# Two rounds of transposes and layer norm inside the last LSTM slots, and a last stage in six parts

## The diff under test

The eight groups of rounds 0 and 1 are transposed inside turns of the last LSTM slots, into banks of the other stream (`EARLY`, `early_bank`), and ScalarE copies each group unnormalised into `x1` (`raw_group`). VectorE takes their statistics from SBUF in those turns, and both engines normalise in place; the roots of the two rounds stand behind turn (1, FIRST_P4 + 5) and behind the last turn. Round 0's aggregation and W1 products use other banks and another order (`first_round`). The input products of a step wait for their gates bank by bank. Some late parts of the hidden-state split and the early sums of the second half move to other turns. In the last stage round 0 is split in two halves too, VectorE scales groups 11, 13 and 15 instead of 15 alone, and of the second batch norm's groups one moves from VectorE to ScalarE and two from ScalarE to GpSimd.

```diff
...
+
+EARLY_ROUNDS = 2
+EARLY = {(1, FIRST_P4 + 4): (0, 1), (0, FIRST_P4 + 6): (2,), (1, FIRST_P4 + 5): (3,),
+         (0, FIRST_P4 + 7): (4,), (1, FIRST_P4 + 6): (5,), (1, FIRST_P4 + 7): (6, 7)}
+
...
+
+
+def early_bank(s, k, c):
+
+    return 1 + c if (s, k) == (1, NSTEP - 1) else 4 * (1 - s) + c
+
+
+def turn_before(s, k):
+
+    return (1, k - 2) if s == 0 else (0, min(k + 1, NSTEP - 1))
+
+
+def early_before(s, k):
+
+    last = EARLY.get(turn_before(s, k), ()) if (s, k) != (1, NSTEP - 1) else ()
+    return max(last) + 1 if last else 0
...
+        LAST_LN = ((0, range(2)), (0, range(2, Q)), (1, range(Q)), (2, range(Q)), (3, range(2)), (3, range(2, Q)))
+        DVE_LAST = (11, 13, 15)
 
...
-        BN2_DVE, BN2_ACT = range(3), range(3, 2 * Q)
+            n = r * Q + q
...
+        BN2_DVE, BN2_ACT = (0, 2), (1, 3, 4, 5)
 
...
+        def unscaled(r, q, k):
+
+            return x1[:, (r * Q + q) * GB + k, :] if r < EARLY_ROUNDS else bank[q][:, k * P:(k + 1) * P]
+
+        def agg_bank(r, q):
+            return bank[q if r == 0 else 4 + q]
+
+        def w1_bank(r, q, h):
+            return bank[((4, 6, 0, 6) if r == 0 else (4, 6, 6, 4))[q] + h]
...
+            for n in range(6, G):
...
+            def to_nat(n, b):
+                for k in range(GB):
+                    last = nc.tensor.transpose(bank[b][:, k * P:(k + 1) * P], column(x_res, n * GB + k), ident[:, :])
+                last.then_inc(res_t_done, 1)
+
             def window_step(s, k):
...
+                if early_before(s, k):
+                    pe.wait_ge(raw_out, early_before(s, k))
                 hi, lo = (windows(x, p, half, i, j) for x in (h_hi, h_lo))
                 for c, gate in enumerate(gates_of(j)):
+                    if k:
+                        pe.wait_ge(w.gate_read, min(gates_before(s, k - 1) + c + 1, gates_before(s, k)))
                     last = split_products(wb(bank[4 * s + c], p), ihw(p), gate, hi, lo, True, j == 0)
                     if j == 0:
                         last.then_inc(w.gate_done, 1)
+                for c, n in enumerate(EARLY.get((s, k), ())):
+                    of, ko = turn_before(s, k)
+                    if n == 0:
+                        sums_ready(pe, 0)
+                    pe.wait_ge(win[of].gate_read, min(gates_before(of, ko) + early_bank(s, k, c) % 4 + 1,
+                                                      gates_before(of, ko + 1)))
+                    to_nat(n, early_bank(s, k, c))
...
                     pe.wait_ge(w.h_hi, splits_before(s, k))
                     for c, gate in enumerate(ALL_GATES):
...
             for s, k in turns():
-                if (s, k) == (1, NSTEP - 1):
-                    pe.wait_ge(win[0].gate_read, gates_before(0, NSTEP))
-                    sums_ready(pe, 0)
-                    for q in range(Q):
-                        to_nat(0, q)
                 window_step(s, k)
 
             def aggregate(r, q):
                 pe.wait_ge(*x1_ready(r, q))
-                if r:
+                if r == 0:
+                    pe.wait_ge(raw_out, min(EARLY_ROUNDS * Q, 6 + q))
+                    pe.wait_ge(win[0].gate_read, gates_before(0, NSTEP))
+                elif r == 1:
+                    pe.wait_ge(w1_read, q + 1 if q < 2 else HC * 3 + q - 1)
+                else:
                     pe.wait_ge(w1_read, r * (HC * Q) + HC * (q // 2 * 2 - Q) + q % 2 + 1)
-                else:
-                    pe.wait_ge(win[1].gate_read, gates_before(1, NSTEP))
                 for k in range(GB):
-                    last = nc.tensor.matmul(bank[4 + q][:, k * P:(k + 1) * P], x1[:, (r * Q + q) * GB + k, :],
+                    last = nc.tensor.matmul(agg_bank(r, q)[:, k * P:(k + 1) * P], x1[:, (r * Q + q) * GB + k, :],
                                             ahatT[:, :], start=True, stop=True)
...
-                if q < 2:
-                    pe.wait_ge(agg_ready, r * Q + (Q if q else 1))
+                if r == 0:
+                    pe.wait_ge(agg_ready, q + 1)
+                    pe.wait_ge(win[1].gate_read, gates_before(1, NSTEP))
+                elif q < 2:
+                    pe.wait_ge(agg_ready, r * Q + (Q if q else 2))
                 elif q == 3 and not alone:
                     pe.wait_ge(agg_ready, r * Q + (Q + 2))
                 for h in range(HC):
-                    if q in (0, 2) or alone:
+                    if r == 0:
+                        if q == 3:
+                            pe.wait_ge(w1_read, HC + h + 1)
+                    elif q in (0, 2) or alone:
                         before = 0 if q == 3 else q - 1
-                        need = r * (HC * Q) + HC * before + h + 1
-                        if need > 0:
-                            pe.wait_ge(w1_read, need)
-                    nc.tensor.matmul(bank[(4 if q in (0, 3) else 6) + h][:, :], w1T[:, h, :], aggT[:, q, :],
+                        pe.wait_ge(w1_read, r * (HC * Q) + HC * before + h + 1)
+                    nc.tensor.matmul(w1_bank(r, q, h)[:, :], w1T[:, h, :], aggT[:, q, :],
                                      start=True, stop=True).then_inc(w1_done, 1)
...
+            def first_round():
+                aggregate(0, 0)
+                aggregate(0, 1)
+                first_product(0, 0)
+                first_product(0, 1)
+                aggregate(0, 2)
+                aggregate(0, 3)
+                first_product(0, 2)
+                first_product(0, 3)
...
-                        pe.wait_ge(*x1_ready(r, q))
...
+                        if r == 1 and q < 2:
+                            pe.wait_ge(w1_read, HC * 2 + q + 1)
+                        elif r == 1:
+                            pe.wait_ge(agg_ready, q + 1)
+                        else:
+                            pe.wait_ge(*x1_ready(r, q))
+                        if r == 1 and q == 0:
+                            sums_ready(pe, 1)
+                        to_nat((r + 1) * Q + q, q)
...
-            for r in range(ITERS):
+            first_round()
+            for r in range(1, ITERS):
                 norm_round(r)
...
+            def raw_group(n, b):
+                act.wait_ge(res_t_done, n + 1)
+                nc.scalar.activation(x1[:, batches(n), :].rearrange("p b d -> p (b d)"), bank[b][:, :],
+                                     ACT.Copy).then_inc(raw_out, 1)
 
...
                     c = q * GB + k
                     last = nc.scalar.activation(
-                        x1[:, r * Q * GB + c, :], bank[q][:, k * P:(k + 1) * P], ACT.Identity,
-                        bias=lnsm[:, 0, 7, c:c + 1], scale=lnsm[:, 0, 4, c:c + 1])
+                        x1[:, r * Q * GB + c, :], unscaled(r, q, k), ACT.Identity,
+                        bias=lnsm[:, r % 2, 7, c:c + 1], scale=lnsm[:, r % 2, 4, c:c + 1])
                 last.then_inc(x1_act, 1)
+
+            for s, k in turns():
+                window_gates(s, k)
+                if (s, k) == (1, NSTEP - 2):
+                    normalise(0, 1)
+                elif (s, k) == (1, NSTEP - 1):
+                    agg_out(0, 0)
+                    agg_out(0, 1)
+                window_tanh(s, k)
+                if (s, k) == (1, NSTEP - 2):
+                    normalise(0, 2)
+                for step in EARLY:
+                    if turn_before(*step) == (s, k) and step != (1, NSTEP - 1) or (
+                            (s, k) == (1, NSTEP - 2) and step == (1, NSTEP - 1)):
+                        for c, n in enumerate(EARLY[step]):
+                            raw_group(n, early_bank(*step, c))
+                if (s, k) == (1, FIRST_P4 + 5):
+                    ln_root(0, ln_var, ln_sd)
+
+            ln_root(1, ln_var, ln_sd, 1)
+            w1_out(0, 0)
+            agg_out(0, 2)
+            w1_out(0, 1)
+            agg_out(0, 3)
+            w1_out(0, 2)
+            normalise(1, 1)
+            w1_out(0, 3)
+            normalise(1, 2)
 
             def norm_round(r):
                 agg_out(r, 0)
-                if r:
+                if r > 1:
                     normalise(r, 2)
                 agg_out(r, 1)
-                if r:
+                if r > 1:
...
-            ln_root(0, ln_var, ln_sd)
-            normalise(0, 1)
-            normalise(0, 2)
-            for r in range(ITERS):
+            for r in range(1, ITERS):
                 norm_round(r)
             for q in (2, 3):
                 w1_out(ITERS - 1, q)
...
+            def ln_factors(st, half, sd_sem, ready, count):
+                msum, dif, ssq, t, r, v, sd, nm = (lnsm[:, half, k, :] for k in range(8))
                 dve.wait_ge(sd_sem, count)
                 newton(st, v, sd, r, t)
-                st.then(V.scalar_tensor_tensor(out=nm, in0=msum, scalar=-0.5, in1=r, op0=ALU.mult,
-                                               op1=ALU.mult))
-                st.settle()
...
+            def raw_stats(*groups):
+                for n in groups:
+                    dve.wait_ge(raw_out, n + 1)
```

(197 more changed lines are left out.)

21 lines of the change are left out of this document (10 added, 11 removed).

## What the kernel has to compute

```python
def gnn0(x):                                   # L0_gnn
    h = relu(adj @ (x @ Wg0 + bg0))
    h = relu(adj @ (h @ Wg1 + bg1))
    for p in 1, 2, 3, 4:                       # window sizes
        nw = 128 // p
        wins = h[:, :nw * p].reshape(64 * nw, p, 128)
        last = lstm_last(Wih[p-1], Whh[p-1], bih[p-1], bhh[p-1], wins)   # last hidden state
        h[:, arange(nw) * p + p - 1] = last
    return h

def gnn1(x):                                   # L1_gnn
    A_hat = D**-0.5 * (adj + I) * D**-0.5      # D from row and column sums
    h = relu(batchnorm((A_hat @ x) @ W1.T + b1))
    return batchnorm(h @ W2.T + b2)

x = layernorm(x + gnn0(x))
x = layernorm(x + gnn1(x))
```

## The kernel as it stood

| | before |
|---|---|
| time, median of 3 runs | 442.4 us (441.5 to 443.03) |
| profiled execution, its own time | 442.41 us |
| its span, first to last instruction | 440.6 us |
| TensorE busy (weight loads) | 413.8 us, 94% (330.5 us) |
| VectorE, ScalarE busy | 330.7 us, 75%; 294.6 us, 67% |
| mean granted TensorE clock | 0.984 |
| chain that ended last | PE 77%, DVE 12%, ACT 9% |

### Its profile

One profiled execution on the slowest core, in us unless ns is written; L12 is line 12 of the kernel. 1 busy time (PEld: TensorE's weight loads), 2 busy tenths in 40 slices (PEclk: granted clock), 3 DMA queues, 4 the chain that ended last, 5 costly groups with the idle time before them and its releaser, 6 DMA issues.

```text
span 440.6 us, 5699 instructions
## 1 busy us (share of the span) xinstructions
PE 413.8 (94%) x2082; PEld 330.5 (75%) x2082; DVE 330.7 (75%) x704; ACT 294.6 (67%) x536; POOL 20.8 (5%) x30
## 2 busy tenths in 40 slices
PE   8999999997999999999999999999289999899893
PEld 8998999975787788989888888888276655344662
DVE  4577777767778778686866887787848886688975
ACT  1466666677767767676766557655459987793476
POOL 2820000000000000000000000000000000000600
PEclk9999999999999999999999999999779999999998
DMA  8220200008000000000000000000000000000045
GB/s 317 103 97 1 97 2 0 1 16 366 0 0 2 1 0 1 0 1 0 1 1 0 2 0 0 1 0 2 0 0 0 3 0 1 0 0 0 2 167 214
DMA packets 5642, 15.44 MB, mean 35 GB/s; under 512 B 752, under 2 KB 752, under 8 KB 5232
## 3 DMA queue, kind: packets, MB, share of 16 engines
q1 hardware_dynamic: 5472, 14.83, 8.9%
q10 hardware_dynamic: 144, 0.26, 0.2%
HBM read 10.90 MB, written 4.19 MB: 34 GB/s over the span
## 4 chain that ended last, share of the span: by engine, by line
PE 77%; DVE 12%; ACT 9%; issue 1%; DMA 1%; ACTq 0%; DVEq 0%
PE bank L349 16%; PE bank L350 16%; PE bank L353 16%; PE bank L357 10%; PE bank L521 6%; PE bank L475 6%; PE bank L460 3%; PE bank L441 2%; ACT x L692 1%; PE bank L507 1%; PE bank L537 1%; DVE cell L764 1%; DVE lnst L1005 1%; DVE hT L769 1%; ACT gi L549 1%; ACT gg L564 1%
## 5 line engine op out<-in xcount | busy, mean ns | idle before, releaser
L349 PE MATMUL bank<-h_hi,lw_lo 128*128 128x512 f32 (+1 forms) x182 | 71.2, 391 | 3.2 <-ACT go L549 3.0
L350 PE MATMUL bank<-h_hi,lw_hi 128*128 128x512 f32 (+1 forms) x182 | 70.6, 388 | 0.0
L353 PE MATMUL bank<-h_lo,lw_hi 128*128 128x512 f32 (+1 forms) x182 | 70.6, 388 | 0.0
L606 ACT ACTIVATE gg<-cell 128x512 f32<-128x512 f32 (+1 forms) x50 | 30.7, 613 | 47.8 <-DVE cell L836 35.5
L549 ACT ACTIVATE gi<-bank,lbias 128x512 f32<-128x512 f32 (+1 forms) x66 | 44.1, 668 | 7.9 <-PE bank L353 6.3
L350 PE MATMUL bank<-hs_hi,lw_hi 128*128 128x512 f32 (+1 forms) x128 | 48.9, 382 | 0.0
L349 PE MATMUL bank<-hs_hi,lw_lo 128*128 128x512 f32 (+1 forms) x128 | 48.9, 382 | 0.0
L353 PE MATMUL bank<-hs_lo,lw_hi 128*128 128x512 f32 (+1 forms) x128 | 48.7, 380 | 0.0
L549 ACT ACTIVATE go<-bank,lbias 128x512 f32<-128x512 f32 (+1 forms) x66 | 44.5, 674 | 0.0
L549 ACT ACTIVATE gg<-bank,lbias 128x512 f32<-128x512 f32 (+1 forms) x66 | 44.3, 671 | 0.0
L349 PEld LDWEIGHTS bank<-h_hi,lw_lo 128*128 128x128 f32 x182 | 34.2, 188 | 12.1 <-ACT go L549 3.2
(11 more groups left out here) (121 smaller groups left out, 755.3 us busy)
## 6 DMA issues: line engine op xcount, KB each, us to landing
x_res<-xs_dram SPq DMA_DIRECT2D x2, 2048.0 KB, 9.4
out_dram<-x SPq DMA_DIRECT2D x16, 256.0 KB, 2.0
xt_in<-xT_dram SPq DMA_DIRECT2D x15, 256.0 KB, 3.6
lw_raw<-lw_dram SPq DMA_DIRECT2D x1, 1536.0 KB, 8.5
mats<-mats_dram SPq DMA_DIRECT2D x1, 384.0 KB, 5.0
xt_in<-xT_dram ACTq DMA_DIRECT2D x1, 256.0 KB, 3.8
mats<-mats_dram SPq DMA_DIRECT2D x1, 256.0 KB, 3.6
lw_raw<-lw_dram SPq DMA_DIRECT2D x1, 256.0 KB, 5.2
```

The costliest lines, as they stand in the source:

```text
L349: nc.tensor.matmul(out, lw_lo[:, wk, cols], hi, start=start, stop=False)
L350: nc.tensor.matmul(out, lw_hi[:, wk, cols], hi, start=False, stop=False)
L353: return nc.tensor.matmul(out, lw_hi[:, wk, cols], lo, start=False, stop=stop)
L606: nc.scalar.activation(gg[:, s, 0:n], cell[:, s, 0:n], ACT.Tanh).then_inc(w.tanh_ready, 1)
```

## Measured

Run time went down by 1.8%.

The changed kernel takes 434.43 us (median of 4 runs, 433.91 to 434.64), the kernel before 442.6 us (median of 4, 441.5 to 443.03): a ratio of 0.982, 95% interval 0.980 to 0.984, 8.2 us off. The forecast was 433.5 us, range 429 to 438. The profiled execution took 434.64 us and spans 432.7 us, against 442.41 and 440.6 us.

A forecast was written before the change was run, and what follows sets the result against it. TensorE was taken to bound the kernel up to about 302 us, then idle 8.3 us. From 442.4 us, 6.5 us net (12.2 us off, added terms back) and 2.4 us in the last stage gave 433.5 us, range 429 to 438.

The forecast's parts named there:

- the last stage: Last stage: TensorE's 1.66 us wait for the first scaled groups goes, VectorE's extra scaling gives 0.7 us; 2.4 us off.
- TensorE's closed gap: Between last LSTM product and aggregation: TensorE proceeds directly, as rounds 0 and 1 are prepared earlier; 8.3 us of idling off.
- The clock: Behind the idle time: about 2.1 us off the 4.9 us stretch that ran at a granted clock of 0.57.
- What comes off the path: LSTM end and norm rounds: 8.3 us idling, about 2.1 us slow clock, 1.8 us of transposes; 12.2 us off.
- round 1's transposes: Full norm rounds: four groups at 0.44 us leave them for the LSTM slots, 1.8 us off.
- What is added: LSTM slots and first round: about 2.7 us of transposes, plus three judged terms of about 1 us each.
- 2.7 us of transposes: LSTM slots: six of the eight transposed groups fall where TensorE has no slack, adding about 2.7 us.
- 1 us of latency at the last two turns: Last two LSTM turns, which belong to one stream: about 1 us more exposed latency, a judgement.
- 1 us of waits on VectorE: LSTM slots: VectorE takes 32 statistics with 0.9 us spare in 6, adding about 1 us of waits, a judgement.
- 1 us of new waits in the first round: First norm round: about 1 us of new waits added, a judgement.
- the rival by which the kernel would have become slower: Mid-LSTM: two 1.28 us table loads; eight loaded turns each growing 1.8 us further gives near 448 us; slower: chance 0.04.
- VectorE's two more scale groups: Last stage: VectorE takes two more scale groups from ScalarE, 0.7 us off.

## Review

### Why the prediction was right, and which of its terms were not

The time was forecast as 433.5 us and is 434.4 us, against 442.6 us before. That it is only 0.9 us off is luck, as two errors cancel: the LSTM slots and norm rounds give 9.4 us instead of 6.5 us, and the last stage, forecast to give 2.4 us, takes 1.5 us more in the trace. The main mechanism, TensorE's closed gap, was right.

- **Main cause: TensorE no longer stands idle between the last LSTM product and the norm rounds.** Layer norm of round 0 is ready by then. TensorE's idle time from the last LSTM product to the last W1 product falls from 10.3 to 1.9 us. When the first aggregation of the changed kernel was held until the last turn was over, with all the early work still in place, 6.3 us of idling and 5.6 us at the lower clock level came back, the stretch up to the last W1 product grew by 8.7 us, and the kernel took 442.7 us, where the kernel before took 441.9 us beside it: all of the gain was lost. So it isn't the relief of ScalarE in the rounds (48.4 to 42.3 us busy) that gives it.
- **The clock.** Forecast: 2.1 us, since behind 8.3 us of idling the granted clock was 0.57 over 4.9 us. With products of zeros in that idle time, and nothing else changed, the kernel before took 439.8 us instead of 442.5 us, and its last W1 product ended 2.1 us earlier (1.9 us, counted from the end of the gap). This term was right within the noise; it is about a quarter of the gain.
- **What comes off the path** was put at 12.2 us (idling, clock, round 1's transposes) and measured 12.8 us. Right.
- **What is added** was put at 5.7 us: 4.7 us in the LSTM slots (2.7 us of transposes, 1 us of latency at the last two turns, 1 us of waits on VectorE) and 1 us of new waits in the first round. The first round has no new wait: up to the last W1 product TensorE waits 1.6 and 0.3 us, as it did before. In the slots, from the first early transpose on, 5.3 us came: 2.6 us more of busy time, and two waits, 1.0 us for the last turn's hidden state, as forecast, and 1.7 us not for VectorE but for ScalarE's first unnormalised copies. The 2.6 us look like the forecast 2.7 us of transposes, but the sixteen single transposes of round 0 had stood ahead of the last turn's products before too, so that the sixteen new ones account for some 1.8 us at the price of round 1's; the rest is not assigned.
- **The largest miss in these stages** is a gain that the sum left out: before any early work starts, the same 1483 matmul records already end 1.9 us sooner (279.7 for 281.6 us). TensorE's waits there for ScalarE's gates and for VectorE's hidden state fell from 3.3 to 1.5 us. It goes with the waits for gates bank by bank, the one change to TensorE's waits in that part, and all five traces of kernels built on the changed one show the 1.5 us, the one built on the kernel before the 3.4 us; no run undid it alone, so the cause stays a reading of the traces. With it the LSTM slots grew by 3.4 us, and 9.4 us instead of 6.5 us came off: 1.9 us by this gain, 1.0 us by the missing waits of the first round, while what came off and what was added, each 0.6 us above its forecast, cancel.
- **The table loads** of the root in the middle of the LSTM, the rival by which the kernel would have become slower, are there (two of 1.28 us), and ScalarE is 2.7 us later at the next gate. With them taken away the kernel took 433.9 us, 8.0 us below the kernel before beside it, which is no more than the changed kernel gains, and in its trace the LSTM ended 0.7 us earlier. The two streams had the slack for the rest: without the loads ScalarE waits 2.0 instead of 0.9 us for the next cell.
- **The last stage** is the step that failed. The forecast took away TensorE's wait of 1.66 us, as the first part is half as long. Counted in the same way it is still 1.4 us (by its product 1.2 us, where it was 1.5 us), because VectorE's variance and factor of the short part now both fall into GpSimd's time, which two further groups had made longer (8.0 for 6.6 us): five steps take 0.59 to 0.72 us each that take 0.17 us otherwise. With GpSimd's work left out these steps took 0.17 us, the wait went, and the kernel took 432.4 us, 10.1 us below the kernel before; the last scaled group then ended 27.3 us behind the factors, 1.0 us sooner than before the change (where two of the variance's steps, 0.47 and 0.64 us, stood beside GpSimd too; that stage was not run without GpSimd, so how much of the 1.0 us is the shorter part is open). The collision costs 2.4 us in the trace and 1.9 us in the time. VectorE stays late from there on: behind the last product, the last scaled group ends 4.5 us later before and 5.9 us later after. How much of this the two further groups cause was not run either; by its 6.6 us of before GpSimd would end at 407.0 us, an estimate, and of the five slow steps only the last would clearly be spared.
- **VectorE's two more scale groups** were put at 0.7 us, for the work that they take from ScalarE. No run gave them back to ScalarE alone, so this term is not measured by itself; the stage as a whole shows nothing of it. What they cost VectorE matters little: with both cut to 4 of 128 columns the kernel took 434.3 us, the time unchanged within the noise. VectorE's wait for ScalarE's root grew from 0.57 to 1.09 us and took up what the first saved; the second gave 0.5 us in the trace.
- **Open:** with the old last stage put back the trace is 1.5 us shorter up to the last scaled group, and it is the trace of the fastest of four runs; the four times lie between 432.8 and 435.3 us, so whether the kernel would be 1.5 us faster with it was not settled. It is not slower by the 2.4 us that the forecast gave the new stage.

### What to carry to other kernels

Look whether preparation that stands between two stages fits inside the turns of the stage ahead, even on a busy engine: here 5.3 us added there took off 12.8 us behind it, of which some 2 us were the clock that TensorE kept by not idling. Look also at how long a product waits for a buffer as a whole: waiting bank by bank went with 1.9 us here, which the forecast had at nothing. Cutting a reduction into smaller parts brings its short dependent steps forward, and what else runs at that moment must be looked at: steps of 0.17 us became 0.6 to 0.7 us beside GpSimd, which ate what the shorter part saved. And when an operation is taken off a late engine, look whether the next thing that engine does waits for another's queue: here that wait grew by the 0.5 us saved.

### What the runs showed of the hardware

- VectorE steps on 128x8 elements with two SBUF inputs take 0.17 us alone, and five of six take 0.59 to 0.72 us while GpSimd runs 0.80 us operations on 128x512; the reciprocal, with one input, takes 0.18 us in both. The Trainium skill, GPSIMD Engine Reference, section 1 Specifications, says that GpSimd shares its SBUF interfaces with VectorE and contends with instructions of two SBUF inputs. By that rule the reciprocal is spared and the others are not. The trace agrees but for one step: the `TENSOR_TENSOR` at 404.56 us, with both inputs in SBUF, took 0.16 us inside GpSimd's time all the same, and its counterpart took 0.18 us inside GpSimd's time in the kernel before.
- After 8.3 us without work the granted clock was 0.57 over the next 4.9 us, after 6.3 us it was 0.50 over 5.6 us; 64 matmul records of zeros in the first of these gaps kept it at 1.00.
